# A fused attention and expert kernel: other products get two places in each quarter of an attention step

## The chip, the cores and the metric

The kernel runs as one program on one core of a Trainium2 chip. The metric is the time of one execution in microseconds of the device. The core's engines work side by side, each with its own queue in program order: TensorE (PE, matrix products into PSUM, its weight loads listed as PEld), VectorE (DVE), ScalarE (ACT), GpSimd (POOL) and SyncE (SP, which here only issues transfers). They wait for each other through semaphores.

## What is computed

Three blocks act on x of 8 batches of 512 tokens of 128 values: half an FFN block, an attention layer, and half the same FFN block again. The FFN block has an attention of its own and then a layer of 8 experts, of which each token uses one.

```python
x = x + 0.5 * ffn(layernorm(x))
x = x + attn(layernorm(x))          # 16 heads of 8, 4 key/value heads, rotation of q and k
x = x + 0.5 * ffn(layernorm(x))

def ffn(x):                          # x: sequences of 512 tokens
    x = x + msa(layernorm(x) * ln1_w + ln1_b)       # softmax(q k^T / sqrt(8)) v, 16 heads of 8, then w_proj
    z = layernorm(x) * ln2_w + ln2_b
    e = argmax(z @ gate_w + gate_b)                 # one of 8 experts for each token
    return x + gelu(z @ w1[e]) @ w2[e]

def attn(x):
    q, k, v = x @ w_q, x @ w_k, x @ w_v             # q, k rotated
    return softmax(q k^T / sqrt(8)) v @ w_o
```

The program computes this for all 8 batches on one core; all three attentions work on sequences of 512 tokens.

## The kernel before

The work runs as two **streams** of attention batches with experts in between and behind. The first stream has 8 batches (the first block's attention), the second 16 (8 of the middle layer, which the code calls not `ffn`, then 8 of the last block). A batch has 16 heads, taken four at a time: an attention **step** n works on four heads (`J` = 4) of one batch, and four steps (`G` = 4) make a batch. With 24 batches there are 96 steps.

A step has four **quarters** (`kt` = 0 to 3), one for each 128 of the 512 keys. In each quarter TensorE makes, for the four heads, the scores of these keys against all queries (L909) and the row maxima's raw scores of a step two ahead (`AHEAD` = 2, L890), and weighs the values with the exponentials of the quarter before (L922). It does this in two **halves** of two heads: two scores, two maxima products, one weighing of eight matmuls, written by `step`. VectorE takes the maxima of each pair of products (L1304), ScalarE the exponentials of each score (L1275). The maxima are then split into three bfloat16 parts (L1147, L1150 on ScalarE, L1313, L1316 on VectorE), turned by TensorE (L897, the product "rows"), copied (L1328) and put by transfer into rows of Q, so that the scores come with the maximum already taken off.

PSUM has eight banks. Four (`ring`) hold the maxima products, one (`outp`) the weighed sums, and three (`scp`, `EXPS` = 3) the scores. **Other products** share the three score banks with the scores, in turn: each score and each other product takes the next of the three, and waits until the engine that empties the bank, three places earlier, has done so (`put_scored`, `bank_for`). The other products of a step n, with r = n mod 4, are

- "rows": the turned maxima of the next step, quarter 1, read by VectorE;
- "out": the turned outputs of two steps (L932, four transposes), at even n, quarter 2, read by VectorE, which divides them by their sums (`normalise`: L1338 and twice L1342). ScalarE copies the sums out of `outp` first, at the end of quarter 0 (L1115), and the next weighing into `outp` waits for that copy;
- for a batch two ahead, "z" (r = 0, quarter 0: the four transposes of the normed rows, L939, from GpSimd's norm), "q" (r = 0, quarter 2, L950), for a middle batch "qs" and "k" (r = 1, quarters 0 and 2) and "ks" (r = 2, quarter 0), for an FFN batch "k" (r = 2, quarter 0), and "v" (r = 2, quarter 2, L957); all are copied by ScalarE, q and k of an FFN batch twice (L1134 and L1136);
- for a batch that is done, "a" and "proj" (r = 3, quarters 0 and 2), and for an FFN batch "n" and "gate" (r = 1, quarters 0 and 2) with the counts that route tokens.

All of them stand at the end of their quarter, behind the second half's weighing, and in one queue order per engine: ScalarE copies behind the quarter's fourth exponential, VectorE behind the quarter's second take of maxima. In quarter 2 "out" and then "q" or "v" follow each other without a score between them. VectorE also makes the statistics of the norms at the ends of quarters (L1384, L1391), and GpSimd splits q and k into bfloat16 parts (L585 to L587) and sends them to scratch.

`Plan` works out this order once: it numbers the places of all products and scores (`put`, `put_scored`, `group`, `slot`), and each engine's program walks the same lists.

Of the kernel before, what the change touches and what calls it, by code (L numbers as in the profile page):

```python
# [11 lines left out]

# [2 lines left out]

# [15 lines left out]
QT = S // P  # L31
# [34 lines left out]
SECOND = ((-4, 0), (-4, 2), (-3, 0), (-3, 2), (-2, 0), (-2, 2))  # L66


TAIL = ((1, ((0, 0), (0, 2))), (1, ((1, 0),)), (1, ((1, 2),)), (1, ((2, 0),)), (2, ((2, 2),)), (1, ((3, 0),)), (1, ((5, 0),)),
        (2, ((5, 2),)), (0, ((7, 0),)))  # L70

# [213 lines left out]
class Plan:  # L285

    def __init__(self, kinds):
        self.kinds = kinds
        self.last = G * len(kinds)
        self.turns, self.release = {}, []  # L290
        self.filled, self.scores, self.score_release = 0, [], []
        self.done = {"dve": 0, "act": 0}
        self.groups = {}
        for n in range(-8, -4):
            self.both(n)
        for n, kt in SECOND:
            self.group(n, kt)
        self.maxima(0)
        for qt in range(QT):
            self.put([("max", 1, qt, j) for j in range(J)])  # L300
        for n in range(self.last):
            for kt in range(QT):
                if n + AHEAD < self.last:
                    self.put([("max", n + AHEAD, kt, j) for j in range(J)])
                for j in range(J):
                    self.scores.append(len(self.score_release))
                    self.score_release.append(("exp", len(self.scores)))
                self.group(n, kt)
        for n in range(self.last, self.last + 8):
            self.both(n)  # L310

# [56 lines left out]
        for qt in range(QT):  # L368
            self.put([("max", n, qt, j) for j in range(J)])

    def slot(self, n, kt):

        names = []
        r = n % G
        if kt == 0 and self.ranked(n) is not None:
            names += [("rank", self.ranked(n))]
        if self.attended(n) is not None:
            names += [("a" if kt == 0 else "proj", self.attended(n))]
        if self.renormed(n) is not None:
            names += [("n" if kt == 0 else "gate", self.renormed(n))]  # L380
        if r == 0 and self.has((n + 8) // G):
            names += [("z" if kt == 0 else "q", (n + 8) // G)]
        if r == 1 and self.has((n + 7) // G) and not self.ffn((n + 7) // G):
            names += [("qs" if kt == 0 else "k", (n + 7) // G)]
        if r == 2 and self.has((n + 6) // G):
            b = (n + 6) // G
            names += [("v" if kt else "k" if self.ffn(b) else "ks", b)]
        return names

    def group(self, n, kt):  # L390
        names = []
        if kt == 1 and 1 <= n + 1 < self.last:
            names += [("rows", n + 1)]
        if kt == 2 and 2 <= n <= self.last and n % 2 == 0:
            names += [("out", n - 1)]
        if kt in (0, 2):
            names += self.slot(n, kt)
        self.groups[n, kt] = names
        if 0 <= n < self.last:
            self.put_scored(names)  # L400
        else:
            self.put(names)
# [6 lines left out]
def stream(nc, c, ctx, a, label, kinds, past, blocks):  # L409
# [6 lines left out]
    if True:  # L416
# [453 lines left out]
        def tensor(pe):  # L870
# [138 lines left out]
            def rank(f):  # L1009
                fill(ranks(bank_for("rank", f), f), "rank", f)  # L1010

            def group(n, kt):
                for kind, i in plan.groups.get((n, kt), ()):
                    if kind == "rows":
                        turn_max(i)
                    elif kind == "rank":
                        rank(i)
                    elif kind == "out":
                        turn_out(i)
                    elif kind == "z":  # L1020
                        turn_normed(i)
                    elif kind == "v":
                        project_v(i)
                    elif kind == "a":
                        turn_attended(i)
                    elif kind == "proj":
                        project_out(i)
                    elif kind == "n":
                        turn_renormed(i)
                    elif kind == "gate":  # L1030
                        gate(i)
                    else:
                        project(kind, i)
# [14 lines left out]
            def step(n, kt):  # L1048
                m = n + AHEAD
                if kt == 0:  # L1050
                    pe.wait_ge(s.max_rows[n % SLOTS], 32 * (n // SLOTS + 1))
                    if m < last:
                        loaded(m)
                for half in range(2):
                    for i, j in enumerate((2 * half + 1, 2 * half)):
                        if half == 1:
                            score(n, kt, j)
                        if m < last:
                            max_score(m, kt, 2 * half + i)
                        if half == 0:  # L1060
                            score(n, kt, j)
                    if kt:
                        weigh(n, kt - 1, half)
                    elif n:
                        weigh(n - 1, QT - 1, half)
                group(n, kt)

            def opening():
                if label == 0:
# [36 lines left out]
        def scalar(act):  # L1106
# [81 lines left out]
                evacuated(nc.scalar.activation(c.turned[:, :], bank, ACT.Identity, bias=c.ln[:, 3:4],  # L1188
                                               scale=c.ln[:, 2:3]), "n", f)

            def group(n, kt):
                if kt == 0 and n % G == 2 and plan.has((n + 6) // G) and not plan.ffn((n + 6) // G):
                    high_part(0, (n + 6) // G)
                if kt == 0 and n % G == 3 and plan.has((n + 5) // G) and not plan.ffn((n + 5) // G):
                    high_part(1, (n + 5) // G)
                for kind, i in plan.groups.get((n, kt), ()):
                    if CONSUMER[kind] != "act":
                        continue
                    filled(act, kind, i)
                    bank = bank_of(kind, i)  # L1200
                    if kind == "z":
                        copy_z(i, bank)
                    elif kind == "v":
                        copy_v(i, bank)
                    elif kind == "a":
                        copy_attended(i, bank)
                    elif kind == "proj":
                        copy_added(i, bank)
                    elif kind == "n":
                        copy_renormed(i, bank)  # L1210
                    elif kind == "rank":
                        copy_rank(i, bank)
                    else:
                        copy_qk(kind, i, bank)
# [43 lines left out]
            def main():  # L1258
                nc.scalar.activation(c.warm[:, :], c.zero[:, 0:1], ACT.Exp)
                for part in range(2):  # L1260
                    max_high(0, part)
                if label:
                    blocks.all_stored(act, HALVES * NBLK)
                for n in range(last):
                    for kt in range(QT):
                        if n == 0 and kt == QT - 1:
                            for i in range(2):
                                stored(act, i, 2)
                        if kt < 2 and n + 1 < last:
                            max_high(n + 1, kt)  # L1270
                        wait(act, s.pv, QT * n + kt - 3)
                        for j in range(J):
                            x = (n * QT + kt) * J + j
                            act.wait_ge(s.scores, x + 1)
                            nc.scalar.activation(prob[:, kt, j ^ 1, :], scp[plan.scores[x] % EXPS][:, :], ACT.Exp,  # L1275
                                                 scale=SCALE).then_inc(s.probs, 1)
                        if kt == 0 and n and n % 2 == 0:
                            copy_out(n - 1)
                        group(n, kt)
                copy_out(last - 1)  # L1280
# [11 lines left out]
        def vector(dve):  # L1292
# [67 lines left out]
                    ins = nc.vector.tensor_copy(ranks_at(i - 1)[:, 0:n], bank[:, QT * E:QT * E + n])  # L1360
                freed(ins, "gate", f)

            def group(n, kt):
                for kind, i in plan.groups.get((n, kt), ()):
                    if kind == "rows":
                        copy_rows(i)
                    elif kind == "out":
# [187 lines left out]
            def main():  # L1555
# [4 lines left out]
                for n in range(last):  # L1560
                    for kt in range(QT):
                        if n + AHEAD < last:
                            take_max(n + AHEAD, kt, 0)
                        if kt < 2 and n + 1 < last:
                            split_max(n + 1, kt)
                        if n + AHEAD < last:
                            take_max(n + AHEAD, kt, 1)
                        group(n, kt)
                        norms(n, kt)
                        choices(n, kt)  # L1570
                    if n == last - 2:
                        table(0)
# [369 lines left out]
```

## Time and profile before

| | |
|---|---|
| median of three runs | 1449.57 us (1448.55 to 1452.65) |
| the profiled execution | 1447.81 us, span of its instructions 1446.1 us |
| busy: TensorE, VectorE, ScalarE, GpSimd | 1321.0, 1161.5, 1088.6, 758.7 us |
| first stream's steps | about 51 to 426 us |
| second stream's steps | about 565 to 1322 us |

The profile has the page of one execution, with lines of instructions grouped by line of code, and a trace that can be asked for the timeline of any stretch, for the busy time in a stretch, and for waits. Busy time of TensorE is modelled at its end (its matmuls are pipelined), so lengths below are taken from start to start. A wait stands in brackets behind the instruction that waited, with the instruction that ended it.

### The profile page before, as it was taken

To read this page: it belongs to the slowest core of one execution; us is meant where nothing else is said; L and a number is where in the kernel's file an instruction comes from. 1 tells how busy PE (TensorE), PEld (TensorE's weight loads), DVE (VectorE), ACT (ScalarE), POOL (GpSimd) and SP (SyncE) were. 2 spreads that over 40 slices of the span, in tenths; PEclk is the share of its full clock that TensorE was granted. 3 is DMA by queue.
4 is the path that set the end of the run, shared out by engine and by line. 5 is a ranking of instruction groups with operands and counts; after the bars stand their busy time and mean duration, and the time that the engine had idled before them with its cause. 6 is when DMAs were issued, how large, how long until landed. Compare 5 with 4: busy or idle time off the path is not lost.

```text
span 1446.1 us, 35231 instructions
## 1 busy us (share of the span) xinstructions
PE 1321.0 (91%) x12036; PEld 555.8 (38%) x12036; DVE 1161.5 (80%) x1905; ACT 1088.6 (75%) x2316; POOL 758.7 (52%) x1141
## 2 busy tenths in 40 slices
PE   3799999999989997999999989999999999998995
PEld 1123333333239872232333223323333333334895
DVE  6899999999945358888999879999999999993541
ACT  2488888887875563888888868888888888787563
POOL 5535466662236684755575465344455655223753
PEclk8699999999999997999999999999999999999998
DMA  2433332321112313321222122222222212101233
GB/s 82 128 107 97 89 81 70 86 81 48 32 36 68 112 56 116 96 57 46 68 68 58 46 68 68 68 57 64 56 64 58 72 54 73 45 24 45 82 111 115
DMA packets 102079, 103.21 MB, mean 71 GB/s; under 512 B 31600, under 2 KB 73648, under 8 KB 101904
## 3 DMA queue, kind: packets, MB, share of 16 engines
q1 hardware_dynamic: 74080, 60.55, 15.3%
q0 software_dynamic: 21216, 36.63, 8.8%
q10 hardware_dynamic: 6608, 3.79, 0.9%
q8 instruction: 100, 1.64, 0.5%
q14 instruction: 75, 0.61, 0.1%
HBM read 54.81 MB, written 44.01 MB: 68 GB/s over the span
## 4 chain that ended last, share of the span: by engine, by line
PE 47%; DVE 23%; ACT 12%; issue 9%; POOL 4%; DMA 2%; SPq 1%; DVEq 0%; ACTq 0%; POOLq 0%
DVE maxima L1304 19%; PE banks L922 13%; PE banks L909 9%; ACT work L1275 8%; PE banks L890 7%; PE banks L1665 4%; PE banks L1674 4%; PE banks L950 3%; PE banks L976 2%; POOL by_token L1648 1%; ACT outT L1115 1%; PE banks L897 1%; PE banks L992 1%; DMA by_token<-work 1%; ACT hi L1136 1%
## 5 line engine op out<-in xcount | busy, mean ns | idle before, releaser
L1304 DVE TENSOR_REDUCE maxima<-banks 128x2 f32<-128x1024 f32 x768 | 914.4, 1217 | 117.5 <-PE banks L890 107.8
L1275 ACT ACTIVATE work<-banks 128x512 f32<-128x512 f32 x1536 | 805.1, 602 | 59.6 <-PE banks L909 50.2
L909 PE MATMUL banks<-Q,K 51*128 51x512 bf16 x1536 | 507.4, 387 | 34.2 <-ACT work L1275 21.9
L890 PE MATMUL banks<-K,Q 48*128 48x512 bf16 x1536 | 491.8, 393 | 22.8 <-DVE maxima L1304 15.9
L922 PE MATMUL banks<-work,V 128*18 128x256 f32 x6144 | 482.8, 387 | 6.1 <-ACT outT L1115 2.5
L909 PEld LDWEIGHTS banks<-Q,K 51*128 51x128 bf16 x1536 | 115.3, 93 | 292.2 <-ACT work L1275 109.0
L922 PEld LDWEIGHTS banks<-work,V 128*18 128x18 f32 x6144 | 103.5, 96 | 262.1 <-issue 206.0
L890 PEld LDWEIGHTS banks<-K,Q 48*128 48x128 bf16 x1536 | 103.4, 94 | 145.6 <-DVE maxima L1304 64.4
L585 POOL TENSOR_TENSOR full<-full,hi 128x512 f32<-128x512 f32 x40 | 46.2, 1155 | 180.1 <-ACT hi L1136 101.2
L1648 POOL DMA_INDIRECT by_token<-work x76 | 76.7, 1009 | 44.8 <-ACT work L1708 33.1
L1674 PE MATMUL banks<-w,work 128*128 x736 | 99.5, 279 | 0.6 <-ACT work L1708 0.6
L1728 DVE COPY work<-w 128x512 f32 x88 | 43.0, 489 | 69.4 <-PE banks L1665 56.7
L1665 PE MATMUL banks<-work 128*128 128x128 f32 x704 | 94.2, 277 | 2.1 <-DVE work L1728 2.1
L1674 PEld LDWEIGHTS banks<-w,work 128*128 128x128 f32 x736 | 91.1, 195 | 1.5 <-issue 1.3
L1665 PEld LDWEIGHTS banks<-work 128*128 128x128 f32 x704 | 86.5, 193 | 4.9 <-DVE work L1728 2.8
L1147 ACT ACTIVATE max_parts<-maxima 128x16 bf16<-128x16 f32 x96 | 20.7, 216 | 81.2 <-DVE maxima L1304 81.2
L1703 ACT ACTIVATE work<-banks 128x512 f32<-128x512 f32 x92 | 54.8, 596 | 33.2 <-PE banks L1665 33.0
L734 POOL DMA_INDIRECT sorted_x<-N,pos x64 | 64.6, 1009 | 20.9 <-issue 12.5
L142 POOL TENSOR_SCALAR root<-moments 128x4 f32<-128x4 f32 x38 | 8.9, 235 | 111.8 <-DVE moments L1391 111.0
L488 POOL DMA_DIRECT2D q_scratch<-hi x100 | 61.2, 619 | 8.0 <-POOL lo L587 5.7
L1698 ACT ACTIVATE work<-banks,ln 128x128 f32<-128x128 f32 x92 | 41.8, 455 | 22.6 <-PE banks L1658 13.9
L143 POOL TENSOR_TENSOR rstd<-root,minus_half 128x4 f32<-128x4 f32 x52 | 54.3, 1045 | 4.4
(199 smaller groups left out, 1401.8 us busy)
## 6 DMA issues: line engine op xcount, KB each, us to landing
Q<-q_scratch SPq DMA_DIRECT2D x188, 96.0 KB, 2.2
q_scratch<-hi POOLq DMA_DIRECT2D x100, 128.0 KB, 3.3
K<-k_scratch SPq DMA_DIRECT2D x188, 48.0 KB
K<-k_scratch SPq DMA_DIRECT2D x188, 32.0 KB
k_scratch<-hi POOLq DMA_DIRECT2D x40, 128.0 KB
work<-sorted_x SPq DMA_DIRECT2D x76, 66.0 KB, 1.9
w<-in_w SPq DMA_DIRECT2D x16, 256.0 KB
N<-by_token SPq DMA_DIRECT2D x14, 256.0 KB, 4.5
```

What stands on the lines that cost most here:

```text
L143: link(eng.tensor_tensor(out, half, c.minus_half[:, :], ALU.pow))
L488: eng.dma_start((c.q_scratch, c.k_scratch)[i][at:at + G, :, HD * k:HD * (k + 1), :].rearrange("g t d n -> (g t) (d n)"), part(b, i, p)).th ...
L734: nc.gpsimd.indirect_dma_start(c.sorted_x[:, :], bass.IndirectOffsetOnAxis(ap=c.pos[:, t:t + 1], axis=0), c.rows[:, t, :], None).then_inc( ...
L890: fill(nc.tensor.matmul(bank, q4[rows, n % SLOTS, j // 2, qt * P:(qt + 1) * P], k4[rows, n % SLOTS, j // 2, :], start=True, stop=True), "m ...
L909: nc.tensor.matmul(scp[place % EXPS][:, :], k4[rows, n % SLOTS, j // 2, kt * P:(kt + 1) * P], q4[rows, n % SLOTS, j // 2, :], start=True, ...
L922: ins = nc.tensor.matmul(outp[32 * j:32 * j + 2 * V1, q], v4[:, n // G % VSLOTS, kt, n % G // 2, j, V1 * odd:V1 * odd + 2 * V1], prob[:, k ...
L1275: nc.scalar.activation(prob[:, kt, j ^ 1, :], scp[plan.scores[x] % EXPS][:, :], ACT.Exp, scale=SCALE).then_inc(s.probs, 1)
L1304: nc.vector.tensor_reduce(c.maxima[:, at:at + 9:8], c.banks[:, k * S:(k + 2) * S].rearrange("p (m n) -> p m n", m=2), AX.X, ALU.max).then_ ...
L1648: nc.gpsimd.indirect_dma_start(c.by_token[:, :], bass.IndirectOffsetOnAxis(ap=x_sb(i)[:, D:D + 1].bitcast(U32), axis=0), y_sb[i % ring], N ...
L1665: ins = nc.tensor.matmul(hp[i % 2][:, t * P:(t + 1) * P], w1(i)[:, t * P:(t + 1) * P], uT[i % 2], start=True, stop=True)
L1674: ins = nc.tensor.matmul(yp, h[i % 2][:, t * P:(t + 1) * P], cols(c.w2, at + t * D, D), start=(t == 0), stop=(t == HT - 1))
L1703: nc.scalar.activation(h[i % 2], hp[i % 2][:, :], ACT.Gelu_apprx_tanh).then_inc(s.gelu, 1)
```

## The change

Each quarter has two places for other products, one behind the weighing of each half. Two tables, `WITHIN` (steps of the main loop) and `OUTSIDE` (ahead of it and behind it), give each product its quarter and half; `work` lists what a step has to do, and `group` picks from it what belongs at one place. `slot` and its quarters 0 and 2 are gone. VectorE takes half-0 products between its two takes of maxima, ScalarE between its second and third exponential. Outside the main loop all places stay as they were. Within it, four products move:

| product | before | after |
|---|---|---|
| out | quarter 2, end | quarter 2, middle |
| z | quarter 0, end | quarter 2, end |
| q | quarter 2, end | quarter 3, end |
| v | quarter 2, end | quarter 3, middle |

```diff
+WITHIN = {"rows": (1, 1), "out": (2, 0), "z": (2, 1), "q": (3, 1), "qs": (0, 1), "k": (2, 1), "ks": (0, 1), "late k": (0, 1),
+          "v": (3, 0), "a": (0, 1), "proj": (2, 1), "n": (0, 1), "gate": (2, 1)}
+OUTSIDE = {"out": (2, 1), "z": (0, 1), "q": (2, 1), "qs": (0, 1), "k": (2, 1), "ks": (0, 1), "late k": (0, 1), "v": (2, 1),
+           "a": (0, 1), "proj": (2, 1), "n": (0, 1), "gate": (2, 1), "rank": (0, 1)}
...
-            for kt in range(QT):
+            for kt, half in itertools.product(range(QT), range(2)):
                 if n + AHEAD < self.last:
-                    self.put([("max", n + AHEAD, kt, j) for j in range(J)])
-                for j in range(J):
+                    self.put([("max", n + AHEAD, kt, 2 * half + j) for j in range(2)])
+                for _ in range(2):
                     self.scores.append(len(self.score_release))
                     self.score_release.append(("exp", len(self.scores)))
-                self.group(n, kt)
+                self.group(n, kt, half)
...
+    def group(self, n, kt, half=1):
+        inside = 0 <= n < self.last
+        names = [("k" if kind == "late k" else kind, b) for kind, b in self.work(n)
+                 if (WITHIN if inside else OUTSIDE)[kind] == (kt, half)]
+        self.groups[n, kt, half] = names
+        if inside:
             self.put_scored(names)
...
                     elif n:
                         weigh(n - 1, QT - 1, half)
-                group(n, kt)
+                    group(n, kt, half)
...
                                                  scale=SCALE).then_inc(s.probs, 1)
+                            if j == 1:
+                                group(n, kt, 0)
...
                             split_max(n + 1, kt)
+                        group(n, kt, 0)
                         if n + AHEAD < last:
                             take_max(n + AHEAD, kt, 1)
                         group(n, kt)
```

TensorE in quarter 2 of a step with r = 0 (a step of the second stream that prepares an FFN batch), before: L922 is a weighing, L932 turns the outputs, L950 projects q, L890 and L909 are maxima products and scores.

```order
L922 MATMUL banks<-work,V 18x256 x4
L909 MATMUL banks<-Q,K 128x512
L890 MATMUL banks<-K,Q 128x512
L909 MATMUL banks<-Q,K 128x512
L890 MATMUL banks<-K,Q 128x512
L922 MATMUL banks<-work,V 18x256 x4
L932 MATMUL banks<-ident,outT 128x128 x4
L950 MATMUL banks<-zT,wqk 128x512
L890 MATMUL banks<-K,Q 128x512
```

The same quarter after; the lines are five higher (L927 weighs, L937 turns the outputs, L944 turns the normed rows for z).

```order
L927 MATMUL banks<-work,V 18x256 x4
L937 MATMUL banks<-ident,outT 128x128 x4
L914 MATMUL banks<-Q,K 128x512
L895 MATMUL banks<-K,Q 128x512
L914 MATMUL banks<-Q,K 128x512
L895 MATMUL banks<-K,Q 128x512
L927 MATMUL banks<-work,V 18x256 x4
L944 MATMUL banks<-ident,normed 128x128 x4
L895 MATMUL banks<-K,Q 128x512
```

The outputs stand between the two halves, two scores ahead of z, which came from quarter 0; q has left the quarter for the end of the next.

VectorE from the row copy in quarter 1 to the end of quarter 3 of a step with r = 2, before (L1304 takes maxima, L1338 and L1342 normalise the outputs, L1384 and L1391 are a norm's statistics):

```order
L1328 COPY maxT<-banks 48x128
L1304 TENSOR_REDUCE maxima<-banks 128x2 x2
L1338 RECIPROCAL recip<-banks 128x32
L1342 TENSOR_TENSOR N<-banks,recip 128x4x32 x2
L1384 BN_STATS stats<-X 128x6 x2
L1304 TENSOR_REDUCE maxima<-banks 128x2 x2
L1384 BN_STATS stats<-X 128x6 x2
```

The same after (lines seven higher):

```order
L1335 COPY maxT<-banks 48x128
L1311 TENSOR_REDUCE maxima<-banks 128x2
L1345 RECIPROCAL recip<-banks 128x32
L1349 TENSOR_TENSOR N<-banks,recip 128x4x32 x2
L1311 TENSOR_REDUCE maxima<-banks 128x2
L1391 BN_STATS stats<-X 128x6 x2
L1311 TENSOR_REDUCE maxima<-banks 128x2 x2
```

The normalisation has one take of maxima of its quarter ahead of it and one behind, where both stood ahead.

## Rows read from the trace of the kernel before

**Rows 1.** Busy time of each engine in three batches: stretch, length, then each engine.
```profile
707.00:754.20 47.20, 46.19 (x432) 14.56 (x428) 42.17 (x59) 39.84 (x86) 28.02 (x32) 1.00 0.22 62
946.60:992.30 45.70, 44.32 (x430) 14.16 (x427) 41.82 (x59) 39.27 (x84) 20.21 (x34) 1.00 0.23 63
1086.30:1135.00 48.70, 46.99 (x446) 15.69 (x444) 45.01 (x74) 40.24 (x86) 29.62 (x54) 1.00 0.23 63
```

**Rows 2.** Timeline (start us, length us, engine, line, operation) of a kind C step, r = 0.
```profile
1086.34 0.39 PE L890 MATMUL banks<-K,Q 48*128 48x512 bf16 x1
...
1092.26 0.39 PE L890 MATMUL banks<-K,Q 48*128 48x512 bf16 x1
...
1094.65 0.66 PE L932 MATMUL banks<-ident,outT 128*128 128x128 f32 x4
...
1096.10 0.39 PE L890 MATMUL banks<-K,Q 48*128 48x512 bf16 x1
...
1096.70 0.59 ACT L1136 ACTIVATE hi<-banks 128x512 bf16<-128x512 f32 x1
...
1098.95 0.39 PE L890 MATMUL banks<-K,Q 48*128 48x512 bf16 x1
...
1100.62 0.39 PE L909 MATMUL banks<-Q,K 51*128 51x512 bf16 x1 [0.18 <-ACT work L1275]
...
1100.88 1.07 DVE L1313 TENSOR_TENSOR max_rest<-maxima,max_parts 128x16 f32<-128x16 f32 x1
```

**Rows 3.** Timeline, second-last batch, r = 0: no z and no q.
```profile
1232.55 0.39 PE L890 MATMUL banks<-K,Q 48*128 48x512 bf16 x1
...
1236.21 0.63 PE L922 MATMUL banks<-work,V 128*18 128x256 f32 x8 [0.51 <-issue]
...
1238.04 0.39 PE L890 MATMUL banks<-K,Q 48*128 48x512 bf16 x1
...
1239.59 2.32 DVE L1304 TENSOR_REDUCE maxima<-banks 128x2 f32<-128x1024 f32 x2
...
1240.90 0.39 PE L890 MATMUL banks<-K,Q 48*128 48x512 bf16 x1
...
1242.21 0.49 DVE L1342 TENSOR_TENSOR N<-banks,recip 128x128 f32<-128x128 f32 x2
```

**Rows 4.** Timeline of a kind C step, r = 2, quarters 2 and 3.
```profile
1118.47 0.39 PE L909 MATMUL banks<-Q,K 51*128 51x512 bf16 x1
...
1118.61 2.34 DVE L1304 TENSOR_REDUCE maxima<-banks 128x2 f32<-128x1024 f32 x2
...
1120.06 1.06 PE L957 MATMUL banks<-wv_ffn,zT 128*128 128x128 f32 x8
...
1123.77 0.39 PE L890 MATMUL banks<-K,Q 48*128 48x512 bf16 x1
```

**Rows 5.** Timeline, TensorE: a half, then a projection alone.
```profile
820.61 0.39 PE L909 MATMUL banks<-Q,K 51*128 51x512 bf16 x1
...
821.71 1.12 PE L950 MATMUL banks<-zT,wqk_mid 128*128 128x512 f32 x2
822.77 0.39 PE L890 MATMUL banks<-K,Q 48*128 48x512 bf16 x1
```

**Rows 6.** Timeline of a kind A step, r = 0, quarters 2 and 3.
```profile
712.71 0.39 PE L890 MATMUL banks<-K,Q 48*128 48x512 bf16 x1
...
713.46 2.52 DVE L1304 TENSOR_REDUCE maxima<-banks 128x2 f32<-128x1024 f32 x2
...
718.80 0.39 PE L890 MATMUL banks<-K,Q 48*128 48x512 bf16 x1
```

**Rows 7.** Timeline, TensorE: the step in which z waits.
```profile
848.76 0.39 PE L890 MATMUL banks<-K,Q 48*128 48x512 bf16 x1
...
856.69 1.09 PE L939 MATMUL banks<-ident,normed 128*128 128x128 f32 x4 [5.32 <-POOL normed L520]
...
867.62 0.39 PE L890 MATMUL banks<-K,Q 48*128 48x512 bf16 x1
```

More of the change, by code:

```diff
@@ L14 @@
 from contextlib import ExitStack
+import itertools
 import numpy as np
@@ L369, in maxima, with work @@
             self.put([("max", n, qt, j) for j in range(J)])
-    def slot(self, n, kt):
-        names = []
+    def work(self, n):
+        found = []
         r = n % G
-        if kt == 0 and self.ranked(n) is not None:
-            names += [("rank", self.ranked(n))]
+        if 1 <= n + 1 < self.last and n >= 0:
+            found += [("rows", n + 1)]
+        if 2 <= n <= self.last and n % 2 == 0:
+            found += [("out", n - 1)]
+        if self.ranked(n) is not None:
+            found += [("rank", self.ranked(n))]
         if self.attended(n) is not None:
-            names += [("a" if kt == 0 else "proj", self.attended(n))]
+            found += [("a", self.attended(n)), ("proj", self.attended(n))]
         if self.renormed(n) is not None:
[L380 to L399, printed above, removed]
+            found += [("n", self.renormed(n)), ("gate", self.renormed(n))]
+        b = (n + 8 - r) // G
+        if r == 0 and self.has(b):
+            found += [("z", b), ("q", b)]
+        if r == 1 and self.has(b) and not self.ffn(b):
+            found += [("qs", b), ("k", b)]
+        if r == 2 and self.has(b):
+            found += [("late k" if self.ffn(b) else "ks", b), ("v", b)]
+        return found
+    def group(self, n, kt, half=1):
[4 more added lines that the diff above has]
+        if inside:
             self.put_scored(names)
@@ L1010, in rank, with group @@
                 fill(ranks(bank_for("rank", f), f), "rank", f)
-            def group(n, kt):
-                for kind, i in plan.groups.get((n, kt), ()):
+            def group(n, kt, half=1):
+                for kind, i in plan.groups.get((n, kt, half), ()):
                     if kind == "rows":
@@ L1189, in copy_renormed, with group @@
                                                scale=c.ln[:, 2:3]), "n", f)
-            def group(n, kt):
-                if kt == 0 and n % G == 2 and plan.has((n + 6) // G) and not plan.ffn((n + 6) // G):
+            def group(n, kt, half=1):
+                if half and kt == 0 and n % G == 2 and plan.has((n + 6) // G) and not plan.ffn((n + 6) // G):
                     high_part(0, (n + 6) // G)
-                if kt == 0 and n % G == 3 and plan.has((n + 5) // G) and not plan.ffn((n + 5) // G):
+                if half and kt == 0 and n % G == 3 and plan.has((n + 5) // G) and not plan.ffn((n + 5) // G):
                     high_part(1, (n + 5) // G)
-                for kind, i in plan.groups.get((n, kt), ()):
+                for kind, i in plan.groups.get((n, kt, half), ()):
                     if CONSUMER[kind] != "act":
@@ L1361, in add_gate_bias, with group @@
                 freed(ins, "gate", f)
-            def group(n, kt):
-                for kind, i in plan.groups.get((n, kt), ()):
+            def group(n, kt, half=1):
+                for kind, i in plan.groups.get((n, kt, half), ()):
                     if kind == "rows":
```

## The prediction, made before the changed kernel was run

> **What bounds the kernel now.** I read the length of three batches first, with the engines' busy time in it, then the timeline of single steps: the waits inside a step decide this case, and no busy share shows them. [rows 1] has one batch (four attention steps) of each of the three kinds that repeat: 47.2 us where the batch that is prepared is a middle one (kind A, five batches), 45.7 us where it is an FFN one (kind B, four), 48.7 us where second norm, gate and routing of an earlier batch come in as well (kind C, eight). TensorE is busy for 46.2, 44.3 and 47.0 us of these, VectorE for 42.2, 41.8 and 45.0: TensorE is what bounds the steps, and VectorE has some 4 to 5 us to spare in a batch, but not at every place. The other seven of the 24 batches are the first of each stream and the last two of each (edges), and one that stalls (below).
>
> TensorE's own beat is plain: a half of a quarter (two maxima, two scores, one weighing) takes 820.61 to 821.71, 1.10 us [rows 5]. Eight of these are 8.8 us of a step that takes about 12. What is left is other products and waits. A projection by itself costs 822.77 - 821.71 = 1.06 us [rows 5]. Turned outputs and q in one place cost 1096.10 - 1094.65 = 1.45 us [rows 2]; turned outputs alone cost 1240.90 - 1238.04 less two halves of 1.10 and 1.17 us, 0.59 us [rows 3] (1.17: the first half of quarter 2 waits a little for the row copy). So **two places cost 0.59 + 1.06 = 1.65 us where one shared place costs 1.45**: each split adds 0.20 us of TensorE. z is four transposes like the turned outputs: 0.59 us.
>
> **z leaves quarter 0.** In a step n with n mod 4 = 0 the first two quarters take 1092.26 - 1086.34 = 5.92 us with z [rows 2] and 1238.04 - 1232.55 = 5.49 us without it [rows 3]. That is 0.43 us and not 0.59, since z was cover: without it TensorE waits 0.51 us ahead of the weighing at 1236.21, for ScalarE's copy of outT. So -0.43 us in kinds B and C; for A, whose z is copied faster, I take -0.25 (between none and 0.43).
>
> **Outputs in the middle of quarter 2, z at its end.** The three score banks are handed out in turn. Turned outputs get bank p, the two scores of the second half p+1 and p+2, and z gets p+3, which is bank p again: z cannot start until VectorE has normalised the outputs. Before, q took p+1 and only the second score of quarter 3 or later met that bank. In [rows 3] VectorE's pair of maxima starts at 1239.59 and the normalisation ends at 1242.21 + 0.49 = 1242.70, 3.11 us later, with two maxima of 1.12 us ahead of it; with one ahead it ends 1.99 us after 1239.59, at 1241.58, and TensorE sees it by 1241.65. TensorE has done both halves and the outputs at 1240.90 (the same pieces in another order). **z waits 0.75 us.** VectorE is that late because the batch statistics of the second norm (kind C alone) stand just ahead. In kind A it starts those maxima at 713.46, 0.75 us after the quarter's start at 712.71 [rows 6] and not 1.55: the normalisation ends at 2.8, z wants its bank at 2.86, no wait.
>
> **q at the end of quarter 3.** Step r = 0 of kind C after the change: 5.49 + 2.86 + 0.75 + z 0.59 + 1.10 + 1.10 + q 1.06, with 0.06 for ScalarE's copy of z ahead of the exponentials: 13.01 us, against 1098.95 - 1086.34 = 12.61 us [rows 2], **+0.40**. Kind A without the wait: quarters 2 and 3 come to 6.71 us against 718.80 - 712.71 = 6.09 us [rows 6]; +0.62 - 0.25 = **+0.37**. What q does behind it: ScalarE copies an FFN q twice, to 1096.70 + 0.59 = 1097.29, 1.19 us after TensorE goes on at 1096.10 [rows 2]; in the new place this stands ahead of the next step's first exponential (0.7 us with the splitting of the maxima), so the fourth score of that quarter comes 1.87 us after the step's start, where it came 1100.62 - 1098.95 = 1.67 us after [rows 2]: **+0.20** for kinds B and C. The 1.67 itself held 0.35 us of waiting for ScalarE, which waited for VectorE's last maxima; q's 1.06 us give VectorE the time for these, so where q is copied once (kind A) the wait goes: **-0.30**.
>
> **v in the middle of quarter 3 (n mod 4 = 2).** By itself v costs about its own 1.06 us [rows 4]. In kind C the normalisation ends 1.99 us after 1118.61, at 1120.60; quarter 3 wants its first score in that bank at 1118.47 + 0.59 + 1.10 = 1120.16 and gets it at 1120.66. Then 1.10 + 1.06 + 1.10 puts the next step at 1123.92 against 1123.77 [rows 4]: +0.15, and in the next quarter the wait for the exponentials behind v's copy takes the place of the one for VectorE, about +0.03. **+0.18** in C, +0.20 in B, where no wait is saved and one share is lost; +0.10 in A, whose v is shorter to copy.
>
> **The stall that z had.** At one step z waits 5.32 us for GpSimd's normed rows, and the step takes 867.62 - 848.76 = 18.86 us [rows 7]. In its new place z is wanted 5.49 + 2.86 = 8.35 us after the start, at 857.1; it starts at 856.69 today, so the stall is gone, with 0.4 us to spare. The step then takes 5.49 + 6.71 + 0.06 = 12.26 us: **-6.6 us**, the one large gain.
>
> **Sum.** C: 0.40 + 0.20 + 0.18 = 0.78, eight times, +6.2. A: 0.37 - 0.30 + 0.10 = 0.17, five times, +0.9. B: 0.25, four times, +1.0 (no steps of its own in the rows; they are C's without VectorE's delay: I take -0.1 + 0.20 + 0.20 less 0.05, between A's 0.17 and C's 0.78). Edges: 0, between -0.3 and +0.4 each. Stall: -6.6. Together +1.5 us. On the profiled execution's 1447.8 us that is 1449.3; the three runs' median lies 1.8 us above that execution, so I forecast **1451.0 us**. No DMA is moved on any queue but by GpSimd's low parts of q, which start about 1.4 us later behind q's copies, more than two steps ahead of the loads that need them, so nothing there reaches the end. Beside VectorE they can: its small subtraction at 1100.88 took 1.07 us with a low part of q on GpSimd beside it [rows 2]. Such a meeting can be moved away or brought about, 1 us of VectorE a batch at most either way, of which VectorE's spare time lets little through; I leave 0.3 us a batch on both sides for the range.
>
> **Rivals.** *Faster: the bank waits go.* Quarter 3 loses time at the bank today: 1098.95 - 1096.10 = 2.85 us for two halves of 1.10 [rows 2]. As a mechanism of this kernel: VectorE finishes its first maxima early enough and frees the outputs' bank before z asks, so that 0.75 + 0.06 + 0.50 us in each of eight batches isn't paid: 1451.0 - 10.5 = 1440.5 us. For it speaks that in kind A VectorE is in time; against it 1239.59 and 1118.61, which the change doesn't move. By the Trainium skill (Perfetto Trace Analysis, Optimization Strategy) the same gap repeating on the engine that should be full can mean that there is too little SBUF or PSUM for the next tile. By that rule, places that no longer share a moment end the gap, and this rival holds; the trace agrees that the gap repeats, and by [rows 3] also that one product alone already meets its own bank.
> *Slower: VectorE frees the outputs' bank late in all batches.* In kinds A and B z asks only 0.06 us after the bank is free. If the normalisation, now ahead of the second pair of maxima, is 0.75 us later there too (a GpSimd operation beside it is enough), nine more batches pay 0.75 + 0.50 us: 1451.0 + 11.3 = 1462 us. It decides from VectorE's start of quarter 2's maxima 0.8 us after the quarter's start; half of it is 1456.6.
> *The stall stays.* If the chain of GpSimd that ends in the normed rows moves with the later steps by over 0.4 us, a part of the 5.32 us is left; all of it gives 1457.6 us.
>
> **How the numbers follow.** The forecast has 0.55, the bank waits gone 0.15, VectorE late everywhere 0.2 (0.05 of it so little that the time stays the same), the stall left 0.1 (0.02 the same). A measurement can tell about 0.3%, 4.3 us, from no change. The forecast's own range is 1446 to 1456 by its unknown terms (the edges 2 us, GpSimd beside VectorE 0.3 us in each of 24 batches, 7 us if all fell on one side); against the median it is 0.08 faster, 0.38 the same and 0.09 slower by that bound. With the rivals: faster 0.08 + 0.15 = 0.23, the same 0.38 + 0.05 + 0.02 = 0.45, slower 0.09 + 0.15 + 0.08 = 0.32; the range that holds 8 in 10 is 1442 to 1459.
>
> **What would show it.** Right: z behind a wait for the normalisation of about 0.75 us in kind C and none in kind A; the weighing in quarter 1 waiting 0.5 us for outT at every step with n mod 4 = 0; no wait for normed rows over 1 us; steps of 13.0 us (C) and 12.2 us (A). Wrong: a z that never waits, a batch of kind C below 48.5 us, or a batch of kind A above 48 us.

## The result, and the profile after

The changed kernel takes 1468.78 us (median of four runs, 1465.02 to 1469.58) against 1449.06 us for the kernel before on the same chip: a ratio of 1.0133, 95% interval 1.0114 to 1.0151, which is 19.7 us slower. The forecast was 1451.0 us with a range up to 1459, so the time lies outside it on the slow side. The profiled execution took 1469.58 us.

The page of the changed kernel (span and first section):

```profile
span 1467.9 us, 35231 instructions
...
PE 1327.9 (90%) x12036; PEld 555.8 (38%) x12036; DVE 1159.3 (79%) x1905; ACT 1091.9 (74%) x2316; POOL 759.5 (52%) x1141
```

Busy times have moved by less than 7 us, TensorE's by most (1327.9 - 1321.0 = 6.9 us), against 21.8 us of span (1467.9 - 1446.1). So most of the loss is waiting. The same three batches as in [rows 1], busy time by stretch:

```profile
718.31:765.69 47.38, 46.18 (x432) 14.52 (x429) 41.89 (x59) 40.11 (x86) 28.03 (x32) 1.00 0.22 61
958.46:1007.98 49.52, 45.60 (x428) 14.10 (x426) 42.00 (x59) 39.69 (x84) 20.17 (x34) 0.97 0.21 58
1104.20:1153.59 49.39, 46.97 (x445) 15.80 (x442) 44.71 (x74) 40.16 (x85) 29.57 (x54) 1.00 0.22 61
```

Kind A is 0.18 us longer (0.17 predicted) and kind C 0.69 us (0.78 predicted); the stretches of [rows 1] have rounded ends, and from step start to step start it is 0.13 and 0.77 us. Kind B is the surprise: 49.52 against 45.70 us, +3.82 where +0.25 was predicted, and its granted clock (the last column but two) is 0.97 where every other stretch has 1.00. TensorE's waits over the whole run show what is new (total, times, longest):

```profile
PE banks L895 <- DMA Q<-maxT: 15.6, 9, 2.6
PE banks L895 <- DVE maxima L1311: 15.3, 26, 1.1
...
PE banks L927 <- issue: 11.0, 22, 0.5
...
PE banks L944 <- DVE N L1349: 5.3, 8, 0.7
```

The last two are the waits that the prediction priced: z waits for the outputs' bank in eight steps (up to 0.7 us), and the weighing waits 0.5 us for ScalarE's copy of outT (the view puts it under "issue"; the rows in the section on the prediction show the copy). The wait for the normed rows of [rows 7], 5.32 us, is gone. The first line was in no sum: TensorE waits nine times, up to 2.6 us, for the transfer that puts the maxima rows into Q. The kernel before has no such wait.

Where it happens: GpSimd, TensorE and SP in the step of a kind B batch with r = 1, which ends at 983.02 in the changed kernel. First before, where the step begins at 958.98 and the next at 968.41 (timeline; SPq and DMA rows are issues):

```profile
957.69 1.16 POOL L585 TENSOR_TENSOR full<-full,hi 128x512 f32<-128x512 f32 x1 [10.20 <-issue]
...
958.98 0.39 PE L890 MATMUL banks<-K,Q 48*128 48x512 bf16 x1
...
961.06 3.05 POOL L488 DMA_DIRECT2D q_scratch<-hi  x5 [0.30 <-POOL lo L587]
...
964.89 1.47 SPq L634 DMA_DIRECT2D Q<-maxT  x2
...
968.41 0.37 PE L890 MATMUL banks<-K,Q 48*128 48x512 bf16 x1
```

The same step after, which begins at 970.74:

```profile
970.74 0.39 PE L895 MATMUL banks<-K,Q 48*128 48x512 bf16 x1
...
972.06 1.16 POOL L590 TENSOR_TENSOR full<-full,hi 128x512 f32<-128x512 f32 x1 [12.74 <-issue]
...
975.43 3.05 POOL L493 DMA_DIRECT2D q_scratch<-hi  x5 [0.30 <-POOL lo L592]
...
976.89 1.47 SPq L639 DMA_DIRECT2D Q<-maxT  x2
...
979.77 0.63 PE L927 MATMUL banks<-work,V 128*18 128x256 f32 x8
...
983.02 0.39 PE L895 MATMUL banks<-K,Q 48*128 48x512 bf16 x1 [2.62 <-DMA Q<-maxT]
...
984.65 1.06 PE L927 MATMUL banks<-work,V 128*18 128x256 f32 x8
...
985.64 2.08 PE L955 MATMUL banks<-zT,wqk 128*128 128x512 f32 x2
```

q now ends the step before, so GpSimd's low part of it starts 1.32 us after this step's start, where it started 1.29 us ahead of it. Its six stores to scratch (five "hi", one "lo", 128 KB each) went out 3.83 us ahead of the maxima rows; now they start only 1.46 us ahead of them and are still being issued when the rows are (five of them take from 975.43 to 978.48 to issue, and the sixth follows). The rows, 2 x 6 KB, are asked for at 976.89 and TensorE gets on with them at 983.02, 6.13 us later. Before, the next step began 968.41 - 964.89 = 3.52 us after they were asked for, with no wait. What the engines and the DMA do meanwhile (stretches with PE, PEld, DVE, ACT, POOL busy, granted clock, DMA share, GB/s):

```profile
980.00:981.00 1.00, 0.39 (x8) 0.00 (x0) 1.00 (x2) 0.74 (x2) 0.00 (x0) 1.00 0.62 149
981.00:982.00 1.00, 0.00 (x0) 0.00 (x0) 0.39 (x1) 0.22 (x1) 0.00 (x0) 1.00 0.89 310
982.00:983.00 1.00, 0.00 (x0) 0.00 (x0) 0.00 (x0) 0.00 (x0) 0.00 (x0) 1.00 0.59 180
...
984.00:988.00 4.00, 4.00 (x20) 0.96 (x18) 2.17 (x3) 2.47 (x6) 0.00 (x0) 0.58 0.00 0
```

By 982.00 all engines stand still and only the DMA is busy. The trace's records of single packets show the meeting itself. The stores' 192 packets of 4,096 bytes move from 976.70 to 982.54, and the rows' 48 packets of 256 bytes among them, from 978.95 to 982.39; before, the rows' packets moved from 966.45 to 967.17, when the stores', begun at 962.32, were all but over (967.01). Behind the wait the granted clock falls (0.58 on average over 984 to 988, near the lower of its two levels, 1.2 GHz), and k's projection takes 2.08 us at 985.64 where a projection takes 1.12 [rows 5].

Step by step, from start to start, the steps with r = 1 and r = 2 that follow an FFN q together take 17.4 us more than in the kernels of runs 1 and 5 below, whose rows come in time, spread over eight pairs: 0.5 to 3.6 us each. (The ninth wait, 0.61 us, is ahead of the second stream's first step and follows no such q.) Six of the eight are the short steps (9.4 us with r = 1 before: kind B and the start of the first stream); only two are of kind C, whose step with r = 1 is some 2 us longer, so that the rows have more time. Of the eight, four fall to the lower clock behind the wait (r = 2 then takes 13.77 to 13.91 us, where it takes 12.39 in the two short ones with a wait and no fall): some 5.8 of the 17.4 us.

### The profile page after: what moved, and what is told of

It reads as the page before. It is cut to its first block, busy times and chain, and to the rows that moved or that the text cites. A ratio compares the mean times of both kernels' runs of the same rounds, so it can differ in the third digit from the quotient of the medians.

```text
span 1467.9 us, 35231 instructions
## 1 busy us (share of the span) xinstructions
PE 1327.9 (90%) x12036; PEld 555.8 (38%) x12036; DVE 1159.3 (79%) x1905; ACT 1091.9 (74%) x2316; POOL 759.5 (52%) x1141
## 4 chain that ended last, share of the span: by engine, by line
PE 57%; DVE 15%; ACT 10%; issue 7%; DMA 5%; POOL 4%; SPq 2%; DVEq 0%; ACTq 0%; POOLq 0%
PE banks L927 17%; DVE maxima L1311 11%; PE banks L914 11%; PE banks L895 9%; ACT work L1280 6%; PE banks L955 4%; PE banks L1673 4%; PE banks L1682 3%; DMA Q<-maxT 3%; PE banks L981 2%; POOL by_token L1656 2%; PE banks L962 1%; POOL sorted_x L739 1%; PE banks L937 1%; PE banks L902 1%
## 5 line engine op out<-in xcount | busy, mean ns | idle before, releaser
L895 PE MATMUL banks<-K,Q 48*128 48x512 bf16 x1536 | 491.2, 394 | 38.8 <-DMA Q<-maxT 15.6
L914 PE MATMUL banks<-Q,K 51*128 51x512 bf16 x1536 | 496.9, 388 | 22.2 <-ACT work L1280 14.8
L927 PE MATMUL banks<-work,V 128*18 128x256 f32 x6144 | 485.2, 388 | 17.2 <-issue 11.0
L927 PEld LDWEIGHTS banks<-work,V 128*18 128x18 f32 x6144 | 104.3, 96 | 283.9 <-issue 216.1
```

What stands on the lines that cost most here:

```text
L895: fill(nc.tensor.matmul(bank, q4[rows, n % SLOTS, j // 2, qt * P:(qt + 1) * P], k4[rows, n % SLOTS, j // 2, :], start=True, stop=True), "m ...
L914: nc.tensor.matmul(scp[place % EXPS][:, :], k4[rows, n % SLOTS, j // 2, kt * P:(kt + 1) * P], q4[rows, n % SLOTS, j // 2, :], start=True, ...
L927: ins = nc.tensor.matmul(outp[32 * j:32 * j + 2 * V1, q], v4[:, n // G % VSLOTS, kt, n % G // 2, j, V1 * odd:V1 * odd + 2 * V1], prob[:, k ...
```

## The experiments

The theory (T): q's later place sends the FFN batch's stores out together with the maxima rows, whose transfer then lands late. The rival R1: the new places themselves (splits, z's bank, q's copies) cost the time. All runs were compared with runs of the kernel before on the same chip.

**1. Hold the stores.** The changed kernel, and GpSimd waits for the next step's maxima rows ahead of the stores:

```diff
                 low_parts(nc.gpsimd, link, i, b)
+                if landed is not None:
+                    pool.wait_ge(s.max_rows[landed % SLOTS], 32 * (landed // SLOTS + 1))
                 if not apart(b):
                     store_both(i, b)
...
-                            low_part(0, b)
+                            low_part(0, b, n + 1)
```

> The changed kernel, but GpSimd holds the six stores of an FFN batch's q until the maxima rows of the next step have landed; all places stay as changed. Theory T (q's later place sends these stores out together with the transfer of the maxima rows, which then lands late): TensorE's waits for the maxima rows in the step after q fall from 15.6 us in all to under 1 us, the clock does not fall behind them, and the time goes from 1468.8 to about 1450 us, the predicted sum. Rival R1 (the new places themselves cost it: splits, z's bank, q's two copies ahead of the exponentials): the waits may go, the time stays at 1464 us or above. Rival R2 (the rows are late for another reason, such as VectorE's later copy of them): the waits stay at over 10 us.

Measured: 1453.24 us against 1449.22, ratio 1.0025 (1.001 to 1.004). The waits, and the same step's SP and GpSimd (waits, then timeline):

```profile
PE banks L929 <- issue: 11.0, 22, 0.5
...
PE banks L946 <- DVE N L1351: 5.3, 8, 0.7
...
PE banks L897 <- DMA Q<-maxT: 0.5, 1, 0.5
```

```profile
962.97 1.47 SPq L639 DMA_DIRECT2D Q<-maxT  x2
...
965.93 3.05 POOL L493 DMA_DIRECT2D q_scratch<-hi  x5 [4.71 <-DMA Q<-maxT]
```

The rows' waits fall from 15.6 to 0.5 us (the one left, at 87.27, is not in such a step), and of the 19.7 us that the change lost on its chip 4.0 are left here, so some 15.7 are back, with every place where the change put it. R1's 1464 us is ruled out, and so is R2, by which the waits would have stayed. The rows' 48 packets now move within 0.92 us (964.32 to 965.24). Without stores beside them the rows land within 2.96 us of their issue (965.93 - 962.97), not 6.13. The hold isn't quite free: GpSimd's work behind it now meets VectorE's. In one step VectorE's small subtraction takes 1.60 us beside GpSimd's (at 321.18 and 321.57; in run 5 the same one takes 0.60), and that step lasts 14.24 instead of 13.25 us.

```profile
321.18 1.60 DVE L1325 TENSOR_TENSOR max_parts<-max_rest,max_parts 128x16 bf16<-128x16 f32 x1
...
321.57 1.17 POOL L590 TENSOR_TENSOR full<-full,hi 128x512 f32<-128x512 f32 x1
```

**2. The collision alone, in the kernel before.** No place is moved; the stores wait until TensorE has turned the maxima rows:

```diff
                 low_parts(nc.gpsimd, link, i, b)
+                if turned is not None:
+                    filled(pool, "rows", turned)
```

> The kernel before, with one thing added: GpSimd holds the six stores of an FFN batch's q until TensorE has turned the maxima rows of that step, so that they go out at the same time as the transfer of these rows, as in the changed kernel. No place is moved. Theory T: waits for the maxima rows of 1 to 3 us appear at the end of the steps with n mod 4 = 1, 10 to 16 us in all, and with the lower clock behind them the time is 1459 to 1470 us. Rival R1 (the places cost it): no such waits, the time stays within 2 us of the kernel before, 1449 us.

Measured: 1455.34 us, ratio 1.0047 (1.0029 to 1.0064). The wait appears in a kernel whose places are all the old ones (waits; then the timeline of one step):

```profile
PE banks L892 <- DMA Q<-maxT: 7.4, 5, 1.8
```

```profile
920.32 3.05 POOL L488 DMA_DIRECT2D q_scratch<-hi  x5 [3.53 <-PE banks L899]
...
920.92 1.52 SPq L634 DMA_DIRECT2D Q<-maxT  x2
...
926.32 0.39 PE L892 MATMUL banks<-K,Q 48*128 48x512 bf16 x1 [1.83 <-DMA Q<-maxT]
```

The cause is enough by itself, but the size was set too high: +6.1 us and 7.4 us of waits, below the 10 to 16 expected. The stores start 0.60 us ahead of the rows here and 1.46 us in the changed kernel; the rows take 5.40 us (926.32 - 920.92), and only one step falls to the lower clock.

**3. q alone moved.** The changed kernel with out, z and v at their old places:

```diff
-WITHIN = {"rows": (1, 1), "out": (2, 0), "z": (2, 1), "q": (3, 1), ... "v": (3, 0), ...
+WITHIN = {"rows": (1, 1), "out": (2, 1), "z": (0, 1), "q": (3, 1), ... "v": (2, 1), ...
```

> The changed kernel's two places, but only q moved (end of quarter 3); turned outputs, z and v stay where they were. Theory T: the waits for the maxima rows are there as in the changed kernel, 12 to 18 us in all with some 5 us of lower clock; q by itself adds its split and its copies, about 0.3 us in each of 17 batches, and the stall for the normed rows of 5 us stays: 1465 to 1475 us. Rival R1 (z behind the outputs' bank and v's place cost it): no more than 1455 us.

Measured: 1468.14 us, ratio 1.0132 (1.0115 to 1.0149), as much as the change loses. The parts are not the same, though: the stall for the normed rows (5.3 us), which z's move ends, is still in it, the waits are 2.5 us shorter, and the clock falls behind two of them.

```profile
PE banks L895 <- DMA Q<-maxT: 13.1, 9, 2.2
```

**4. Outputs and v alone moved.** z and q at their old places:

```diff
-WITHIN = {"rows": (1, 1), "out": (2, 0), "z": (2, 1), "q": (3, 1), ... "v": (3, 0), ...
+WITHIN = {"rows": (1, 1), "out": (2, 0), "z": (0, 1), "q": (2, 1), ... "v": (3, 0), ...
```

> The changed kernel's two places, but z and q back at their old ones; only the turned outputs (middle of quarter 2) and v (middle of quarter 3) are moved. Theory T: no wait for the maxima rows over 1 us in all; splits of 0.2 us and q's wait for the outputs' bank of about 0.7 us in kind C, 0.2 to 0.4 us a batch: about 1454 us (1449 to 1458), with the stall for the normed rows of 5 us in it. Rival R1 (the places cost it): 1460 us or more with no wait for the maxima rows.

Measured: 1457.72 us, ratio 1.0065 (1.0039 to 1.0091). The rows are waited for once (1.0 us), q waits for the outputs' bank:

```profile
PE banks L955 <- DVE N L1349: 4.3, 8, 0.5
...
PE banks L895 <- DMA Q<-maxT: 1.0, 1, 1.0
```

This is within what T expected (1449 to 1458), at its upper end, and its interval reaches R1's 1460 us, so it is runs 1 to 3 that decide between the two. The places of out and v do cost time by themselves, 8.5 us with z and q left where they were: a batch of kind C takes 0.74 us more, one of kind B 0.38 and one of kind A about 0.25.

**5. Half of the stores held.** As run 1, but three of the six stores go out at once:

```diff
+                for k, _ in enumerate(store(pool, i, b, s.stored[i], (0, 1, 2))):
+                    if k == 2 and landed is not None:
+                        pool.wait_ge(s.max_rows[landed % SLOTS], 32 * (landed // SLOTS + 1))
```

> The changed kernel, but only the last three of the six stores of an FFN batch's q wait until the maxima rows of the next step have landed; the first three go out at once, beside the transfer of the rows. Theory T (the rows wait behind the bytes of the stores that are in flight with them): TensorE's waits for the maxima rows lie between those of the changed kernel (15.6 us) and of the kernel with all six held (0.5 us), 2 to 9 us in all, and the time between 1453 and 1462 us. Rival R3 (any store of GpSimd in flight delays the rows, whatever its bytes): 13 us or more of waits, 1464 us or more.

Measured: 1451.94 us against 1447.34, ratio 1.0030 (1.0018 to 1.0041), and 1.1 us of waits: less than expected. This one wait, at 617.09, is ahead of a step that follows no FFN q (runs 4, 6 and 7 have it too); behind an FFN q there is none.

```profile
PE banks L896 <- DMA Q<-maxT: 1.1, 1, 1.1
```

```profile
963.30 1.88 POOL L493 DMA_DIRECT2D q_scratch<-hi  x3 [0.30 <-POOL lo L592]
...
964.75 1.47 SPq L639 DMA_DIRECT2D Q<-maxT  x2
...
968.31 1.19 POOL L493 DMA_DIRECT2D q_scratch<-hi  x2 [3.14 <-DMA Q<-maxT]
```

The stores start 1.45 us ahead of the rows, as in the changed kernel, but only three are there. The rows then land within 3.56 us, against 2.96 with none and 6.13 with six. The expectation left out the slack: the rows have about 3.5 us before TensorE wants them, which swallows what three stores add. That any store delays them the same is ruled out.

**6 and 7. What is worth keeping.** The new places only for the step that stalls, in the kernel before, with that one batch's stores held:

```diff
+LATE = {"out": (2, 0), "z": (2, 1), "q": (3, 1)}
...
+        late = inside and n % G == 0 and self.has(n // G + 2) and self.ffn(n // G + 2) and not self.ffn(n // G + 1)
+        return {**WITHIN, **LATE} if late else WITHIN if inside else OUTSIDE
```

> The kernel before, with the changed places for the one step that stalls for the normed rows (the step that prepares the first FFN batch after the middle): turned outputs in the middle of quarter 2, z at its end, q at the end of quarter 3, and that batch's stores of q held until the maxima rows have landed. All other steps as before. From the rows of the changed kernel: the stalled step 18.86 to 12.29 us, the step behind it +0.23 us, nothing else moved: -6.3 us, about 1443 us (1441 to 1446). A rival: the stall is put down wrongly and comes back at a later place: within 2 us of 1449 us.

Measured: 1441.0 us against 1447.34, ratio 0.9956 (0.9943 to 0.9969), 6.4 us faster. The step (timeline, TensorE), where z no longer waits:

```profile
849.48 0.39 PE L902 MATMUL banks<-K,Q 48*128 48x512 bf16 x1
...
857.82 0.66 PE L951 MATMUL banks<-ident,normed 128*128 128x128 f32 x4
...
861.77 0.39 PE L902 MATMUL banks<-K,Q 48*128 48x512 bf16 x1
```

It takes 12.29 us, where it took 18.86 [rows 7]. The seventh kernel also puts q alone at the end of quarter 3 for the middle batches, which store theirs by another way:

```diff
+        if r0 and not self.ffn(n // G + 2):
+            return {**WITHIN, "q": (3, 1)}
```

> As the kernel with the one changed step, and besides q alone at the end of quarter 3 in the steps that prepare a middle batch (kind A), whose q is stored by another way. From the rows of the kernel with q alone moved: +0.18 us in the step with n mod 4 = 0 and -0.32 us in the next, -0.14 us in each of five or six batches: -0.7 to -0.8 us more, about 1442 us; this is below what the runs can tell apart, so the trace's steps decide it. A rival: q's later place delays the turning of the middle batch's q and with it something behind: 1445 us or more.

Measured: 1439.39 us, ratio 0.9946 (0.9926 to 0.9966), 7.8 us faster than the kernel before. Its steps of kind A show the +0.18 and -0.32 us that were expected (12.01 and 11.31 us, from 11.83 and 11.63); the two intervals overlap, so the runs don't tell it from the sixth. The sixth and seventh beat both kernels.

## Why the prediction was wrong

The step that failed is a term put at nothing, in one sentence behind the sum: "No DMA is moved on any queue but by GpSimd's low parts of q, which start about 1.4 us later behind q's copies, more than two steps ahead of the loads that need them, so nothing there reaches the end." It asked who waits for the moved stores, and so soon nobody does. It didn't ask which other transfer they meet, and there it cost 15.0 us of waits for the rows (15.6 less the ninth) and, with the clock, 17.4 us over the steps. The 1.4 us holds for kind C (1.4 to 1.5). In the short steps the low part comes 2.6 us later against the step that the transfer of the rows belongs to (1.32 after its start instead of 1.29 ahead). None of the rivals had it either: all three were about banks and GpSimd's chain of norms.

By the Trainium skill (DMA: Bandwidth & Descriptors, Issuing engines are not separate DMA queues), transfers started by different engines run on the same 16 DMA engines and interleave. That rule speaks against this change, and the traces agree that a transfer of SP is slowed by GpSimd's stores: 2.96 us from issue to landing without them, 6.13 with six. By the Trainium skill (DMA: Bandwidth & Descriptors, Queues, rings and completion order) a DMA engine changes between its queues packet by packet. The trace agrees that the rows' packets run among the stores' (978.95 to 982.39), but the last of them moves only 0.15 us ahead of the end of the stores' last, and how long a small transfer waits by that rule no run here separates; 3.2 us for 12 KB is what it came to.

The other steps, by their own numbers:

| step of the prediction | predicted | after |
|---|---|---|
| r = 0 step, kind C | 13.01 us | 13.02 |
| z's wait for the outputs' bank, kind C | 0.75, eight times | 0.66 on average, eight times |
| r = 0 step, kind A; z waits there | 12.20, no wait | 12.18, no wait |
| weighing waits for outT | 0.5 us at each r = 0 | 0.51, 22 times in all |
| r = 1: kinds B and C, kind A | +0.20, -0.30 | +0.23 and +0.17 (rows in time), -0.32 |
| r = 2: C, B, A | +0.18, +0.20, +0.10 | +0.18, +0.18 (rows in time), +0.10 |
| the stalled step | 12.26, from 18.86 | 12.29 |

The rows behind them: kind C from 1104.20 to 1117.22 with z's and the weighing's waits, then kind A from 718.31 to 730.49, then the stalled step from 860.46 to 872.75 (timeline of the changed kernel, TensorE; the ScalarE row is the copy of outT, which ends 0.11 us ahead of the weighing, and the VectorE row the normalisation that z waits for):

```profile
1104.20 0.39 PE L895 MATMUL banks<-K,Q 48*128 48x512 bf16 x1
...
1107.14 0.62 ACT L1120 ACTIVATE outT<-banks 128x512 f32<-128x512 f32 x1
...
1107.87 0.63 PE L927 MATMUL banks<-work,V 128*18 128x256 f32 x8 [0.51 <-issue]
...
1112.73 0.49 DVE L1349 TENSOR_TENSOR N<-banks,recip 128x128 f32<-128x128 f32 x2
...
1113.28 0.66 PE L944 MATMUL banks<-ident,normed 128*128 128x128 f32 x4 [0.66 <-DVE N L1349]
...
1117.22 0.39 PE L895 MATMUL banks<-K,Q 48*128 48x512 bf16 x1
...
718.31 0.39 PE L895 MATMUL banks<-K,Q 48*128 48x512 bf16 x1
...
726.65 0.66 PE L944 MATMUL banks<-ident,normed 128*128 128x128 f32 x4
...
730.49 0.39 PE L895 MATMUL banks<-K,Q 48*128 48x512 bf16 x1
...
860.46 0.39 PE L895 MATMUL banks<-K,Q 48*128 48x512 bf16 x1
...
868.80 0.66 PE L944 MATMUL banks<-ident,normed 128*128 128x128 f32 x4
...
872.75 0.39 PE L895 MATMUL banks<-K,Q 48*128 48x512 bf16 x1
```

With the rows in time the sum's +1.5 us is to be compared with runs 1 and 5: +3.6 (1.4 to 5.8) and +4.3 us (2.6 to 5.9). The profiled executions say +0.9 and +1.9 (spans 1447.0 and 1448.0 against 1446.1). Taken from step start to step start, the steps of both streams in run 5's profiled execution come to +1.5 us, the predicted sum: 0.75 to 0.77 us in kind C, 0.05 to 0.16 in A, 0.33 in B and -6.2 in the stalled batch (-6.6 in the step itself). In run 1 they come to +3.7, of which three steps that are longer than in run 5, the one at 321.18 among them, make 2.1. So the sum holds for the steps, and the times of whole runs lie 2 to 3 us above it; that rest isn't placed. Then +1.5 and the 17.4 us of late rows make 18.9 of the 19.7 us.

The rivals: VectorE freeing the outputs' bank late in all batches would have given 1462 us, nearest to the time, but by a mechanism that didn't occur (z waits in eight steps, none of kind A). The bank waits didn't go, and the stall didn't stay.

What stays open: why the clock falls behind four of the eight waits and not behind the others. They overlap in length: the wait that ends at 884.03 took 1.63 us and a fall followed, the one that ends at 125.19 took 2.28 and none did.

## What to carry to other kernels

When a product is moved, follow every transfer that it leads to, and ask not only who waits for that transfer, but which short transfer on the critical path is now in flight beside it. A bulk store that nobody waits for soon can be held by one wait until the short one has landed; here that gave back some 15.7 us, and holding half of it did as well. And a change that pays at one place and costs a little at all others should be made at that place alone.

## What was not expected of the hardware

- In the steps shown, two transfers of 6 KB took 2.96 us from issue until an engine went on with them beside no stores, 3.56 beside three stores of 128 KB that were started 1.45 us ahead, 6.13 beside six started 1.46 us ahead, and 5.40 beside six started 0.60 us ahead. Over the six short steps it was 5.05 to 6.13 in the changed kernel, and 3.93 to 5.40 in run 2. Three stores in front added 0.6 us; the other three, asked for when the rows' own issue had begun, added 2.6 us more: being asked for first did not protect the small transfer.
- Behind a wait for the rows TensorE can fall to the lower clock although it is working again: eight weighing matmuls take 0.63 us at 979.77, ahead of the wait that ends at 983.02, and 1.06 us at 984.65 behind it. Two of the four falls came 1.58 us behind the end of the wait (at 885.61 and 984.60), the other two at its end (waits up to 76.68 and 933.35). That added 1.4 to 1.5 us to the step, in half of the steps with such a wait.
